# Two transposes moved from TensorE to DMA in a fused linear-attention and ternary-FFN kernel

### What does this kernel compute?

```python
xn = _layernorm(x)
# attention: H = 16 heads, D = 32, chunks of 128 tokens
q, k, v = xn @ Wq.T, xn @ Wk.T, xn @ Wv.T
phi_q, phi_k = elu(q) + 1, elu(k) + 1
A = where(tril, einsum('bhncd,bhnsd->bhncs', phi_q, phi_k), 0)
num = A @ v + phi_q @ S_prev            # S_prev: sum of phi_k^T v over earlier chunks
den = A.sum(-1) + phi_q @ Z_prev + 1e-6
attn = (num / den) @ Wp.T + bp
# FFN: 4-bit activations after a Hadamard transform, ternary weights
xh = xn @ hadamard(512)
scale = max(max(abs(xh), -1), 1e-5) / 7
xq = clip(round(xh / scale), -8, 7) * scale
ffn = xq @ ternary(weight).T
out = x + attn + ffn
```

### What was edited?

- The normalised x is no longer transposed on TensorE. ScalarE writes an fp16 high part `xh` beside the fp32 `xn`, VectorE subtracts them into a low part `xl`, tile by tile, and eight DMA transposes for each group (issued by SyncE) write `xt_hi` and `xt_lo`.
- Quantised `u` is no longer transposed on TensorE. ScalarE writes it as fp16 `q16`, and four DMA transposes for each group write `qt`. They stand in SyncE's queue behind the loads of the denominators.
- The next group's statistics stand behind each q block's product on VectorE, its variance behind the first butterfly, and ScalarE normalises its first tile between the first and second tile of v.
- Quantisation loses two of its small VectorE instructions per tile; tiles 0 to 2 are quantised ahead of the first mask, tile 3 behind it.
- The residual of the last tile goes through a buffer of its own, so that the next x is loaded before the store of the group before.
- In a query block the key-value sums stand ahead of the carried values, and the FFN product alone waits for `qt`.

The core of the diff (buffers, semaphores, constants and the first group's setup are left out):

```diff
+            def turn_high(t):
+                sp.dma_start(xt_hi[:, :, cols(t)], xh[:, t, :], transpose=True).then_inc(x_turned, 16)
+
+            def turn_low(t):
+                sp.dma_start(xt_lo[:, :, cols(t)], xl[:, t, :], transpose=True).then_inc(x_turned, 16)
...
             def step(i, first, last):
-                if not first:
-                    store(i - 1)
                 if not last:
                     sp.wait_ge(xn_ready, TILES * (i + 1))
                     sp.wait_ge(xb_ready, TILES * (i + 1))
                     sp.dma_start(x_in[:], xg[bass.ds(i + 1, 1)].rearrange("a p t e -> p (a t) e")
                                  ).then_inc(x_loaded, 16)
+                if not first:
+                    store(i - 1)
...
+                def turn_q(j):
+                    sp.wait_ge(signs_loaded, 16)
+                    sp.wait_ge(q_cast[j], i + 1)
+                    sp.dma_start(qt[:, j % 2, :, :], q16[:, j % 2, :], transpose=True).then_inc(qt_ready[j], 16)
+
+                turn_q(0)
+                turn_q(1)
+                turn_q(2)
+                if not last:
+                    sp.wait_ge(signs_loaded, 16)
+                    sp.wait_ge(xhi_ready, TILES * (i + 1))
+                    sp.wait_ge(v_full, TILES * (i + 1))
+                    for t in range(TILES):
+                        turn_high(t)
+                turn_q(3)
+                if not last:
+                    for t in range(TILES):
+                        sp.wait_ge(signs_loaded, 16)
+                        sp.wait_ge(xlo_ready[t], i + 1)
+                        turn_low(t)
...
             def residual(i, t):
+                if t == TILES - 1:
+                    pool.wait_ge(x_loaded, 16 * (i + 1))
+                    wait(pool, xb_moved, i)
+                    xb_tile = xb_next[:]
+                else:
+                    wait(pool, o_ready, TILES * (i - 1) + t + 1)
+                    xb_tile = xb[:, t, :]
+                pool.tensor_tensor(xb_tile, x_in[:, t, :], bp_row[:], ALU.add).then_inc(xb_ready, 1)
...
                 if t == 0:
-                    pool.wait_ge(x_loaded, 16 * (i + 1))
-                    wait(pool, o_ready, TILES * i - 1)
-                elif t == TILES - 1:
-                    wait(pool, o_ready, TILES * i)
-                pool.tensor_tensor(xb[:, t, :], x_in[:, t, :], bp_row[:], ALU.add).then_inc(xb_ready, 1)
...
                 block_state(0)
+                if not last:
+                    layer_norm_rstd(i + 1)
                 for t in range(TILES):
                     last_butterfly(i, t)
-                if not last:
-                    layer_norm_rstd(i + 1)
...
                 y_low(TILES - 1)
+                if not last:
+                    for t in (3, 0, 1):
+                        residual(i + 1, t)
                 add_residual(i, TILES - 2)
                 if not last:
-                    for t in range(TILES - 1):
-                        residual(i + 1, t)
+                    residual(i + 1, 2)
...
-            def high_part(i, t):
-                act.wait_ge(xt_full, TILES * i + t + 1)
-                wait(act, v_full, TILES * i)
-                act.activation(xt_hi[:, :, cols(t)], ps_x[t].rearrange("p (c n) -> p c n", c=KC),
-                               ACT.Copy, scale=X_SCALE).then_inc(xhi_ready, 1)
-
-            def layer_norm_apply(i, t):
+            def layer_norm_apply(i, t, hi_ready):
 
                 if t == 0:
                     act.wait_ge(ln_rstd, 2 * (i + 1))
+                    wait(act, x_turned, 16 * 2 * TILES * i)
+                act.activation(xh[:, t, :], x_in[:, t, :], ACT.Identity, scale=rstd[:, t:t + 1],
+                               bias=shift[:, t:t + 1]).then_inc(hi_ready, 1)
                 act.activation(xn[:, t, :], x_in[:, t, :], ACT.Identity, scale=rstd[:, t:t + 1],
                                bias=shift[:, t:t + 1]).then_inc(xn_ready, 1)
...
+                def move_residual():
+                    act.wait_ge(xb_ready, TILES * (i + 1))
+                    wait(act, o_ready, TILES * i)
+                    act.activation(xb[:, TILES - 1, :], xb_next[:], ACT.Copy).then_inc(xb_moved, 1)
+
                 values(0)
                 hadamard_odd(0)
+                if not last:
+                    layer_norm_apply(i + 1, 0, xhi_ready)
                 values(1)
                 hadamard_odd(1)
...
+                move_residual()
...
+                def round_off(j):
+                    act.wait_ge(u_ready, TILES * i + j + 1)
+                    wait(act, ffn_full, TILES * i + j - 1)
+                    wait(act, qt_ready[(j + 2) % TILES], 16 * (i + j // 2))
+                    act.activation(q16[:, j % 2, :], u_round[:, j, :], ACT.Copy, bias=-ROUND).then_inc(q_cast[j], 1)
+
+                round_off(0)
+                round_off(1)
                 for j in range(TILES):
-                    act.wait_ge(qt_full, TILES * i + j + 1)
-                    wait(act, ffn_full, TILES * i + j - 1)
-                    act.activation(qt[:, j % 2, :], ps_qt, ACT.Copy, bias=-ROUND_LOW).then_inc(qt_ready, 1)
                     if j == 0:
                         values(TILES - 1)
+                        if not last:
+                            layer_norm_apply(i + 1, 1, xhi_ready)
                     else:
                         y_high(j - 1)
+                    if j == 1 and not last:
+                        layer_norm_apply(i + 1, 3, xhi_ready)
                     act.wait_ge(ffn_full, TILES * i + j + 1)
...
                     act.activation(ffn[:, j % 2, :], ps_o[:], ACT.Copy,
-                                   scale=tok_scale[:, j:j + 1]).then_inc(ffn_drained, 1)
-                    if j < 2 and not last:
-                        layer_norm_apply(i + 1, 2 * j)
-                        layer_norm_apply(i + 1, 2 * j + 1)
-                if not last:
-                    for t in range(TILES):
-                        high_part(i + 1, t)
+                                   scale=u_max[:, j:j + 1]).then_inc(ffn_drained, 1)
+                    if j < 2:
+                        round_off(j + 2)
+                    if j == 0 and not last:
+                        layer_norm_apply(i + 1, 2, xhi_ready)
...
-            def low_part(i, t):
-                dve.wait_ge(xhi_ready, TILES * i + t + 1)
-                dve.scalar_tensor_tensor(out=xt_lo[:, :, cols(t)], in0=ps_x[t].rearrange("p (c n) -> p c n", c=KC),
-                                         scalar=X_SCALE, in1=xt_hi[:, :, cols(t)],
-                                         op0=ALU.mult, op1=ALU.subtract).then_inc(xlo_ready, 1)
+            def low_part(i, t, lo_ready):
+                dve.wait_ge(xn_ready, TILES * i + t + 1)
+                dve.tensor_tensor(xl[:, t, :], xn[:, t, :], xh[:, t, :], ALU.subtract).then_inc(lo_ready, 1)
...
                     dve.tensor_tensor(qz[:, m, :], z_cum[:, m, :], phi_q[:, m, :], ALU.mult).then_inc(qz_ready, 1)
+                    if not last:
+                        layer_norm_stats(i + 1, m)
...
-                    dve.wait_ge(u_small, 5 * at + 1)
-                    dve.tensor_scalar(u_max[:, t:t + 1], u_abs[:, t:t + 1], HAD / X_SCALE, ABS_MIN,
+                    dve.wait_ge(u_small, 3 * at + 1)
+                    dve.tensor_scalar(u_max[:, t:t + 1], u_abs[:, t:t + 1], 1.0 / Q_MAX, U_MIN,
                                       ALU.mult, ALU.max).then_inc(u_small, 1)
-                    dve.wait_ge(u_small, 5 * at + 2)
+                    dve.wait_ge(u_small, 3 * at + 2)
                     dve.reciprocal(u_inv[:, t:t + 1], u_max[:, t:t + 1]).then_inc(u_small, 1)
-                    dve.wait_ge(u_small, 5 * at + 3)
-                    dve.tensor_scalar(u_mul[:, t:t + 1], u_inv[:, t:t + 1], Q_MAX * HAD / X_SCALE, None,
-                                      ALU.mult).then_inc(u_small, 1)
-                    dve.tensor_scalar(tok_scale[:, t:t + 1], u_max[:, t:t + 1], 1.0 / Q_MAX, None,
-                                      ALU.mult).then_inc(u_small, 1)
-                    dve.wait_ge(u_small, 5 * at + 5)
-                    dve.tensor_scalar(u_round[:, t, :], u_round[:, t, :], u_mul[:, t:t + 1], ROUND,
+                    dve.wait_ge(u_small, 3 * at + 3)
+                    dve.tensor_scalar(u_round[:, t, :], u_round[:, t, :], u_inv[:, t:t + 1], ROUND,
                                       ALU.mult, ALU.add).then_inc(u_ready, 1)
 
+                if not last:
+                    dve.wait_ge(ln_stats, 10 * (i + 1) + TILES)
                 butterfly(0)
                 if not last:
-                    for t in range(TILES - 1):
-                        layer_norm_stats(i + 1, t)
+                    layer_norm_variance(i + 1)
                 butterfly(1)
+                if not last:
+                    low_part(i + 1, 0, xlo_ready[0])
                 dve.wait_ge(den_ready, i + 1)
                 dve.reciprocal(den[:], den[:]).then_inc(inv_ready, 1)
```

(151 more changed lines are left out.)

5 lines of the change are left out of this document (removed).

### What did one profiled run look like?

How to read it: one execution, slowest core, us unless ns; L and a number is a source line. 1 busy time by engine, 2 the same in 40 slices (tenths; PEclk the granted TensorE clock), 3 DMA queues, 4 the chain that set the end, 5 groups by cost and what they waited for, 6 DMA issues and landing times.

```text
span 2166.8 us, 64131 instructions
## 1 busy us (share of the span) xinstructions
PE 2121.7 (98%) x25682; PEld 1202.9 (56%) x25682; DVE 1631.9 (75%) x3146; ACT 1080.4 (50%) x1847; POOL 988.7 (46%) x1002
## 2 busy tenths in 40 slices
PE   5999999999999999999999999999999999999998
PEld 3555555555555555555555555555555555555554
DVE  7777777877777777778777777777777777777775
ACT  4554544555445545445554455454445454455543
POOL 5444454444444444544444444445444444444454
PEclk8999999999999999999999999999999999999999
DMA  3122102111102211112111021211112110111111
GB/s 123 41 60 59 39 20 59 59 59 39 56 22 59 59 59 39 29 50 59 59 46 51 20 59 59 59 39 39 40 59 59 53 44 20 59 59 59 39 40 41
DMA packets 51594, 107.67 MB, mean 50 GB/s; under 512 B 7792, under 2 KB 7920, under 8 KB 51568
## 3 DMA queue, kind: packets, MB, share of 16 engines
q1 hardware_dynamic: 51568, 107.30, 16.7%
HBM read 72.68 MB, written 34.60 MB: 50 GB/s over the span
## 4 chain that ended last, share of the span: by engine, by line
PE 88%; DVE 7%; ACT 2%; issue 2%; DMA 0%; DVEq 0%; POOL 0%; POOLq 0%; ACTq 0%
PE ps_r L807 38%; PE ps_o L807 21%; PE ps_y L967 6%; PE ps_o L997 6%; PE ps_r L928 5%; PE ps_r L769 3%; PE ps_y L945 3%; PE ps_t L955 2%; PE ps_t L981 2%; PE ps_y L851 2%; DVE u_pair L671 1%; DVE stats L549 1%; ACT qt L522 1%; DVE u_abs L678 1%; PE ps_r L867 1%
## 5 line engine op out<-in xcount | busy, mean ns | idle before, releaser
L338 POOL TENSOR_TENSOR u_round<-u_pair 128x256 f32<-128x256 f32 x256 | 180.6, 727 | 414.7 <-DVE u_pair L671 412.8
L468 ACT ACTIVATE phi_e<-ps_r,g_neg 128x512 f32<-128x512 f32 x256 | 176.0, 687 | 369.5 <-PE ps_r L807 365.4
L715 DVE TENSOR_TENSOR a_sb<-ps_r,causal 128x512 f32<-128x512 f32 x512 | 317.7, 683 | 34.6 <-PE ps_r L928 34.6
L345 POOL TENSOR_TENSOR o_sb<-both,xb 128x512 f32<-128x512 f32 x128 | 162.3, 1268 | 338.1 <-DVE both L563 338.1
L643 DVE SCALAR_TENSOR_TENSOR phi_k<-phi_e,phi_scale,phi_z 128x512 f32<-128x512 f32 x128 | 162.6, 1270 | 127.4 <-ACT phi_e L473 127.4
L530 ACT ACTIVATE ffn<-ps_o,tok_scale 128x512 f32<-128x512 f32 x128 | 88.0, 688 | 311.0 <-PE ps_o L997 157.9
L398 POOL TENSOR_TENSOR y_lo<-y_sb,y_hi 128x512 f16<-128x512 f32 x128 | 148.2, 1158 | 152.2 <-ACT y_hi L517 152.2
L383 POOL TENSOR_TENSOR s_diag<-s_sum,pair_block 128x256 f32<-128x256 f32 x128 | 107.8, 842 | 210.5 <-PE ps_y L967 175.6
L470 ACT ACTIVATE phi_z<-ps_r,phi_scale,g_qk 128x512 f32<-128x512 f32 x256 | 197.4, 771 | 0.0
L807 PE MATMUL ps_r<-xt_hi,wk_hi 128*128 128x512 f16 x512 | 194.1, 379 | 1.8 <-DVE wp_lo L614 1.8
L807 PE MATMUL ps_r<-xt_hi,wq_hi 128*128 128x512 f16 x512 | 194.1, 379 | 0.9 <-ACT phi_z L470 0.9
(11 more groups left out here) (200 smaller groups left out, 4455.1 us busy)
## 6 DMA issues: line engine op xcount, KB each, us to landing
x_in<-in_L_attn_x_dram SPq DMA_DIRECT2D x32, 1024.0 KB, 7.0
z_cum<-den_rows SPq DMA_DIRECT2D x128, 256.0 KB, 4.5
out_dram<-o_sb SPq DMA_DIRECT2D x32, 1024.0 KB, 5.2
phi_q<-in_L_attn_Wq_dram SPq DMA_DIRECT2D x1, 1024.0 KB, 7.3
phi_k<-in_L_attn_Wk_dram SPq DMA_DIRECT2D x1, 1024.0 KB, 9.6
z_cum<-in_L_attn_Wv_dram SPq DMA_DIRECT2D x1, 1024.0 KB, 11.7
v_tok<-in_L_attn_Wp_dram SPq DMA_DIRECT2D x1, 1024.0 KB, 13.7
a_sb<-in_L_ffn_weight_dram SPq DMA_DIRECT2D x1, 1024.0 KB, 14.4
```

The source lines that it names most:

```text
L338: pool.tensor_tensor(u_round[:, t, half * (E // 2):(half + 1) * (E // 2)].rearrange("p (b n) -> p b n", b=2), u_pair[:, t % 2, 0, :, :], u ...
L345: pool.tensor_tensor(o_sb[:, t, :], both[:, 0, :], xb[:, t, :], ALU.add).then_inc(o_ready, 1)
L468: act.activation(phi_e[:, m % 2, :], ps_p[m % 2], ACT.Relu, scale=g_neg[:, w:w + 1]).then_inc(parts, 1)
L715: dve.tensor_tensor(a_sb[:, m, :].rearrange("p (h n) -> p h n", h=HPB), ps_r[:, :, m * CHUNK:(m + 1) * CHUNK], causal[:, :].unsqueeze(1).b ...
```

### What were the times without the change?

| What | Before |
|---|---|
| time, median of 3 runs (lowest to highest) | 2169.12 us (2168.09 to 2169.28) |
| the profiled execution: its time, its span | 2169.62 us, 2166.8 us |
| granted TensorE clock, mean | 0.995 |
| busy: PE (matmuls) | 2121.7 us, 98% |
| busy: DVE (VectorE) | 1631.9 us, 75% |
| busy: ACT (ScalarE) | 1080.4 us, 50% |
| busy: POOL (GpSimd) | 988.7 us, 46% |
| chain that ended last, shares | PE 88%, DVE 7%, ACT 2%, issue 2% |

### What happened to the run time?

The edit cost 4.4% of the run time.

The changed kernel takes 2267.03 us (2252.52 to 2274.86, 4 runs) against 2169.2 us before: 1.0442 times as long, 95% interval 1.0397 to 1.0487. It is 98 us slower, where 2131 us was forecast.

The account below looks back on a forecast made before the run. The prediction took TensorE, busy 98% of the span, as the bound: 3.9 us saved a group less 2.7 us given back leaves 1.2 us, 38 us in all, so about 2131 us, range 2055 to 2235 us.

Parts of the forecast that it names:

- The first term: On TensorE, removing the transposes of x (69.7 us), of quantised u (50.8 us) and 5.3 us of waits saves 126 us.
- 2.7 us of the 3.9 us are given back: Per group, new waits behind v and for the quantised tile return some 2.7 us of TensorE's 3.9 us saving.
- The wait in the v stage: ScalarE normalises the next group's first tile between v's first and second tiles, delaying v: 1 to 2 us of TensorE's wait.
- The wait for the first quantised tile: Before the FFN product, a ScalarE pass, denominators' loads and a DMA transpose delay the quantised tile: 0 to 3 us.
- the added quantisation: VectorE's added quantisation ahead of the first mask pulls the same way as the new waits; no size given.
- The opposite case: Slow DMA transposes delay quantised tile and x's low parts; 7 us against 3.9 us a group, about 2268 us; slower: 0.37.

### Why was the prediction wrong?

**The main cause of the 98 us is the place of TensorE's loop in its own program, and the prediction's sum had no term for it.** It took the instructions that leave TensorE's program for a gain and set only waits for other engines against them. The change takes instructions out before and inside the loop. After it TensorE stood still ahead of a group's first k projection behind 17 of the loop's 29 jumps back, 44.9 us in all, while its instruction queue loaded 172 packets against 19: nine for each such wait. With nothing but 128 waiting instructions put at the start of TensorE's program, both went (19 packets, no such wait), and the changed kernel took 2204.66 us in place of 2267.03: 62 us of the 98 us. With 256 it took 2267.06 us. And the kernel before, moved by 115 instructions, took 2212 us in place of 2171 us, with 29 such waits and 281 packets. A count of the program's instructions fits, if 41 to 90 instructions that the program doesn't show stand ahead of it. The loop of before (1660 instructions, from the 1806th on) and the changed one moved by 128 then lie in seven blocks of 256; the changed one (1586, from the 1702nd on), the same moved by 256, and that of before moved by 115 lie in eight. This count is worked out, not measured. It doesn't say why in the changed program only 17 of the 29 jumps waited (14 when moved by 256), with no packet at the others, and all 29 in the kernel before moved by 115; that stays open.

The Trainium skill says in "Runtime: NRT & Kernel Launch", section "Instruction fetch mechanics", that TensorE's instruction memory holds 128 KiB, is refilled in 16 KiB blocks of 256 instructions while the current one runs, and that a taken branch forces a fetch when its target isn't in the current window of two pages. By an estimate from these figures seven blocks and the next one fill the 128 KiB, and eight blocks and the next one don't fit; the traces agree, with packets of 16 KB, a return of the waits at a shift of 256, and no packet at the jumps of the kernel before. The window of two pages, and the section's sentence that the memory is only two cache lines, disagree with a loop of 1660 instructions that jumped back without a packet, and the measurement decides.

**Many of these waits cost more than their length.** At one of them, after 2.91 us of standing still, the clock granted to TensorE fell to 0.58 over the next 4 us, which is its lower level of 1.2 GHz for most of them, and the first 36 matmuls of the k projection took 9.47 us in place of 7.77 us. The clock fell like that at 11 of the 17 waits, and at nine of the 32 waits for a group's first quantised tile; at the 29 shorter waits of the kernel before moved by 115 instructions (0.6 to 1.9 us) it did not. In the profiled executions the changed kernel and the one moved by 128 differ by 75.8 us: 44.9 us of waits, and 31.2 us more in which TensorE was busy with the same matmuls (2085.7 against 2054.5 us).

**The first term, 126 us or 3.9 us a group taken from TensorE, was too large.** It summed the busy times of the transposes' rows, 69.7 and 50.8 us, and the waits beside them. But successive matmuls overlap in the records. Read from the start of one stage to the start of the next, the transposes of x took 0.97 and 0.93 us and those of u 0.24, 0.33, 0.24 and 0.23 us of a group: 2.9 us. The stretch from the first scores to the next k projection agrees: 30.17 us before and 29.43 us in the changed kernel moved by 128, with 2.27 us of new waits in it, so 3.0 us of work less.

**The step "2.7 us of the 3.9 us are given back" fails even with the loop well placed: 3.5 us came back for 3.0 us taken.** The wait in the v stage, behind ScalarE's early normalisation, was estimated at 1 to 2 us a group and came so: 0.8 us of named waits, and the stretch from the k projection to the scores grew from 35.86 to 37.10 us, by 1.2 us. The wait for the first quantised tile was estimated at 0 to 3 us; it measured 2.06 us a group in the changed kernel, and 1.65 us in one group of the kernel moved by 128, with 0.62 us more ahead of the second block's key-value sums. So this group takes 66.53 us against 66.03 us before, which would be 16 us over 32 groups, where 38 us less was forecast.

**What sets the price in the first two query blocks is not the queue, as the prediction reasoned, but VectorE's work, of which it named the added quantisation without a price.** The wait for the tile was the queue's: with the denominators' loads cut to 32 columns it fell from 58.5 us to 0.3 us for the whole kernel. But a group took 66.53 us with it and without it. VectorE now quantises the last tile and makes a low part of x ahead of adding the first block's state, 2.1 us together; with the queue's wait and without it, it adds the state 46.2 us after the k projection, GpSimd's product follows, and the second block's key-value sums start after 47.4 us. This is read from the traces; no run took that work off VectorE. So the forecast met the size of the tile's wait and the reason for it, but not what a group pays. With the state and the division put ahead of that quantisation the kernel took 2302.81 us, 98 us more than the 2204.66 us without this move, since TensorE then waited 81.2 us for VectorE's masks, at a lower clock. No order of VectorE's work that costs TensorE nothing was found.

**What is left of the 98 us.** The changed kernel moved by 128 took 2204.66 us against 2170.81 us before, 34 us more. In its profiled execution, the fastest of four, the span is 23.7 us longer than before: 14 us are the 0.5 us of 29 groups, 8.3 us more were lost in the first two groups, where the granted clock was 0.95, and 1.6 us in one group at 0.97. The three other executions were 10 to 18 us longer than the profiled one, with a granted clock of 0.985 to 0.991 against 0.995; where they lost it was not traced. The 19 us that the cut loads of the denominators gave (2185.19 against 2204.66 us) lie there too: the profiled spans differ by 7 us, none of it in the groups of 66.5 us, and the four runs with cut loads had a clock of 0.996 to 0.998.

**The opposite case named 2268 us, the measured 2267 us, by a mechanism that did not occur.** It took the quantised tile to come 3 us late, the low parts of x 3 us late, and 1 us behind v. The low parts were not late: each transpose held the queue for 1.2 us and landed after 2.5 us, the last low part by about 951 us where TensorE stood still until 955.39. Moved by 128 instructions, the kernel had the same transposes and no such wait. The agreement is chance.

### What carries over to other kernels?

A change that adds or removes instructions of TensorE ahead of a long loop or in it can move that loop across the blocks in which instructions are loaded: compare the packets of the instruction queue before and after, and if they grew, shift the program by some waiting instructions before judging the change. Price removed matmuls from stage start to stage start, not from a row's summed busy time. When work leaves a saturated engine, follow the other engines' order as well, and ask of a new wait what would end next if it were gone: here TensorE waited for a queue, and without that wait VectorE's order held it to the same time. A new wait can also cost TensorE clock, so look at the granted clock behind it.

### What did the runs show of the hardware?

- A jump back in TensorE's program at which instructions were loaded again cost 1.2 us in the mean in the kernel before moved by 115 instructions (29 waits, 262 packets more) and 2.6 us in the changed kernel (17 waits, 153 packets more): some nine packets of 16 KB each.
- At 11 of those 17 waits, of 2.45 to 3.0 us, the clock granted to TensorE fell to its lower level; at the 29 of 0.6 to 1.9 us it did not.
- 128 instructions that only wait on a reached semaphore took 17.3 us on TensorE, 256 took 31.3 us: 0.11 to 0.14 us each.
- A DMA transpose of a 128x512 fp16 tile held SyncE's queue for 1.2 us and landed after 2.4 to 2.5 us; issued behind four loads of 256 KB one landed after 4.7 us.
